# Second attention step: ScalarE writes the comparison of all four column quarters

## The diff under test

`SIGNS` holds, for either step, how many of the four quarters ScalarE compares. For the second step it goes from 3 to 4. The first step keeps 3.

```diff
-SIGNS = (3, 3)
+SIGNS = (3, 4)
```

## The computation

```python
def _top_p_attention(X, W1, W2, W3):
    q = X @ W1.T @ W2.T
    k = X @ W3.T
    logits = q @ k.T / TAU                 # 4096 x 4096
    probs = softmax(logits, axis=-1)
    idx = argsort(-probs, axis=-1)
    sp = take_along_axis(probs, idx, axis=-1)
    cs = cumsum(sp, axis=-1)
    keep_sorted = cs - sp < TOP_P          # 0.9
    mask = zeros(bool).at[rows, idx].set(keep_sorted)
    A = probs * mask
    return A / maximum(A.sum(-1, keepdims=True), 1e-12)
...
for n in range(2):
    A = _top_p_attention(Xa, W1, W2, W3)
    Xf = R @ Xf                            # R: adj + eye, rows normalised
    Xa = A @ Xa
    Z = Z + Xf @ U1[n].T + Xa @ U2[n].T
```

## Where the time went without the edit

| | |
|---|---|
| median of three runs | 3372.28 us (3369.19 to 3374.88) |
| the profiled execution | 3370.25 us, span 3368.5 us |
| mean granted TensorE clock | 0.775 |
| TensorE matmul busy | 1821.2 us (54%) |
| VectorE busy | 2201.6 us (65%) |
| ScalarE busy | 1311.7 us (39%) |
| GpSimd busy | 1301.4 us (39%) |

### One profiled run, no edit

How to read it: one execution, slowest core, us unless ns; L and a number is a source line. 1 busy time by engine, 2 the same in 40 slices (tenths; PEclk the granted TensorE clock), 3 DMA queues, 4 the chain that set the end, 5 groups by cost and what they waited for, 6 DMA issues and landing times. The chain is left out here.

```text
span 3368.5 us, 39729 instructions
## 1 busy us (share of the span) xinstructions
PE 1821.2 (54%) x12781; PEld 1511.6 (45%) x12781; DVE 2201.6 (65%) x5789; ACT 1311.7 (39%) x1934; POOL 1301.4 (39%) x817
## 2 busy tenths in 40 slices
PE   4888200888888877999999998112214110030300
PEld 4787200466666663888888887002113110030200
DVE  4888320688787754888888886188883723646533
ACT  2343000688888863667676665011101100100100
POOL 0000365266666550545454545401111036235073
PEclk9999655899999988999999999556656655565655
DMA  8999210000000002222222231000000112022110
GB/s 322 423 425 423 68 54 1 1 4 4 5 4 4 5 5 76 84 91 92 91 91 93 90 97 56 2 0 2 2 2 27 32 46 68 20 90 73 29 51 26
DMA packets 88583, 259.38 MB, mean 77 GB/s; under 512 B 21392, under 2 KB 48592, under 8 KB 75824
## 3 DMA queue, kind: packets, MB, share of 16 engines
q1 hardware_dynamic: 72496, 230.66, 19.0%
q0 software_dynamic: 15872, 26.12, 2.9%
HBM read 239.26 MB, written 17.47 MB: 76 GB/s over the span
## 5 line engine op out<-in xcount | busy, mean ns | idle before, releaser
L1182 POOL TENSOR_TENSOR l_prob<-l_prob,l_logit 128x1024 f32<-128x1024 f32 x256 | 599.6, 2363 | 736.5 <-ACT l_logit L1201 731.2
L1304 PE MATMUL l_acc_ps<-rows,l_turned 128*128 128x129 f32 x4096 | 571.7, 287 | 50.2 <-ACT l_turned L1210 50.2
L1304 PEld LDWEIGHTS l_acc_ps<-rows,l_turned 128*128 128x128 f32 x4096 | 526.2, 201 | 66.2 <-ACT l_turned L1210 66.1
L1356 DVE MAX8 l_cand<-l_logit 128x8 f32<-128x128 f32 x2048 | 402.4, 276 | 11.0 <-ACT l_logit L1193 4.6
L1210 ACT ACTIVATE l_turned<-l_turn_ps 128x512 f32<-128x512 f32 x512 | 300.6, 602 | 267.0 <-PE l_turn_ps L1293 266.7
L1293 PE MATMUL l_turn_ps<-unit_matrix,l_prob 128*128 128x128 f32 x2048 | 319.0, 286 | 81.3 <-POOL l_prob L1182 77.9
L1293 PEld LDWEIGHTS l_turn_ps<-unit_matrix,l_prob 128*128 128x128 f32 x2048 | 244.5, 146 | 159.8 <-POOL l_prob L1182 113.7
L167 PE MATMUL nb_r_ps<-rows,nb_adj_t 128*128 128x129 f32 x2048 | 257.7, 291 | 100.0 <-DMA nb_adj_t<-adj_tiles 100.0
L167 PEld LDWEIGHTS nb_r_ps<-rows,nb_adj_t 128*128 128x128 f32 x2048 | 252.8, 206 | 104.7 <-issue 53.7
L1220 ACT ACTIVATE l_prob<-l_logit,l_neg_top 128x1024 f32<-128x1024 f32 x256 | 292.8, 1149 | 12.9 <-DVE l_neg_top L1364 12.8
L1280 PE MATMUL l_logit_ps<-k_t,q_t 64*128 64x512 f32 x1024 | 276.0, 637 | 11.6 <-ACT l_logit L1193 8.6
(11 more groups left out here) (325 smaller groups left out, 2923.2 us busy)
## 6 DMA issues: line engine op xcount, KB each, us to landing
adj_rows<-adj SPq DMA_DIRECT2D x32, 2048.0 KB, 19.2
nb_adj_t<-adj_tiles SPq DMA_DIRECT2D x64, 1024.0 KB, 14.7
l_adj_t<-adj_tiles SPq DMA_DIRECT2D x128, 512.0 KB, 3.9
xa_dram<-l_out_tile SPq DMA_DIRECT2D x64, 64.0 KB, 2.1
kv_dram<-kv SPq DMA_DIRECT2D x1, 4096.0 KB, 12.5
hp_dram<-hp SPq DMA_DIRECT2D x1, 2112.0 KB, 9.6
pl_number<-columns SPq DMA_DIRECT2D x1, 2048.0 KB, 8.8
z_dram<-result SPq DMA_DIRECT2D x1, 2048.0 KB, 8.7
```

The source lines that it names most:

```text
L1182: nc.gpsimd.tensor_tensor(p[:, wide(c)], p[:, wide(c)], mask[:, wide(c)], ALU.mult).then_inc(kept_ready, 1)
L1304: last = nc.tensor.matmul(acc_ps[:, :], turned[g % 2][:, a * P:(a + 1) * P], rows[:, 4 * g + a, :], start=(g == 0 and a == 0), stop=(g == ...
L1356: V.max(cand[:, s * G8:(s + 1) * G8], logit[t % 3][:, s * SEG:(s + 1) * SEG])
```

## A guess before measuring

The prediction took TensorE as the second step's limit, waiting on ScalarE's first turned group. About 31 tiles times 1.05 to 1.10 us, 33 to 34 us on 3372.3, gave 3405 us, 8 times in 10 between 3396 and 3411.

## On the chip

The edit cost 1.8% of the run time.

| | before | after |
|---|---|---|
| median | 3372.23 us (3369.19 to 3374.88) | 3432.96 us (3430.67 to 3434.42) |
| ratio | | 1.018, 95% interval 1.0162 to 1.0197 |
| span of the profiled execution | 3368.5 us | 3428.4 us |
| ScalarE busy | 1311.7 us | 1342.3 us |
| GpSimd busy | 1301.4 us | 1211.9 us |

The kernel is 60.7 us slower, outside the range of 3396 to 3411 us. All of it arises in the second step: its first sign starts at 1343.2 us before and at 1343.4 us after, its last at 2085.4 and at 2146.9 us.

A forecast was written before the change was run, and what follows sets the result against it.

The forecast's parts named there:

- where the loop closes: Second step: TensorE waits for ScalarE's copy of the first turned group, 0.85 us late in the tile shown.
- the price of a sign: ScalarE's fourth sign, ahead of that copy, costs 1.10 us, or about 1.05 where its end overlaps the next instruction.
- GpSimd's relief: Second step: dropping GpSimd's comparison of the fourth quarter buys nothing, as its product has six us of slack.
- the step from the wait to the sum: TensorE's wait grows by one sign a tile; about 31 tiles times 1.05 to 1.10 us gives 33 to 34 us.
- the predicted sum: Second step: 33 to 34 us added by the fourth sign over about 31 tiles, on 3372.3 us.

The follow-up runs named there:

- the first filling: Changed kernel plus three TensorE matmuls of 512 columns per tile, result unread, in the wait for ScalarE's first turned group: 3436.09 us, ratio 1.018.

## Review

### Why the prediction was right in its direction and too small

**The main cause of the measured outcome.** The fourth sign stands in the one stretch of ScalarE's order that TensorE waits for. It adds 1.04 us to that wait in every tile, which is 32 us over 31 tiles, and with the idle time that grew from 0.85 to 1.89 us TensorE's granted clock falls to its 1.2 GHz level behind the wait in more than half of the tiles. Each fall costs 1.62 us: 16 of 28 tiles in the middle of the step took 26.58 us or so, with the clock at 0.94 of full speed on average, where the other 12 took 24.96 us at 1.00. These 28 tiles took 55.1 us more than before, which is 28 x 1.04 and 16 x 1.62. The whole step, about 31 tiles, comes by the same rates to an estimate of 32 us for the wait and 29 us (31 x 16/28 x 1.62) for the clock, 61 us together; 60.7 were measured.

**Right: where the loop closes.** The prediction said that ScalarE takes the finished product, works without a gap to the first turned group, and that TensorE waits there. With the fourth sign the wait went from 0.85 to 1.89 us, so nothing in the loop took the delay up, and with the same sign moved to a place where ScalarE itself waits the kernel took 3374.74 us, the time of the kernel before (ratio 1.0, 0.999 to 1.001).

**Right: the price of a sign.** It was put at 1.05 to 1.10 us; three signs in a row take 3.24 us where two take 2.20, so 1.04, the lower end to within 0.01.

**Right: GpSimd's relief buys nothing.** With GpSimd's comparison kept and a useless sign of the same length put on ScalarE at that place, the kernel took 3435.57 us, the same as the changed one within the uncertainty.

**Wrong: the step from the wait to the sum.** "TensorE's wait grows by the same" was right, but the sum of 33 to 34 us (31 tiles times the length of one sign) priced a wait at its own length and took all matmuls behind it at the speed of before. The granted clock of 1.00 was carried over to the changed kernel without a reason, when it had been seen only with a wait of 0.85 us. The second term, some 26 to 29 us, is missing from the sum altogether. It is shown by filling the wait: with two useless matmuls of 1.77 us in it and the work of ScalarE and GpSimd left alone, the granted clock was 1.00, every tile took 24.96 us, and the kernel took 3409.22 us, 34.5 us over the kernel before beside it (ratio 1.0104, 1.0087 to 1.0121). That is close to the predicted sum, in a kernel whose clock did not fall.

On the clock, the Trainium skill, "TensorE: Matmul & The Clock Gate", Part 1, says that the array's clock is gated to 1.2 GHz unless recent activity releases it, and that the windows in which activity is watched run freely, without regard to the kernel. The trace agrees with the first: behind one wait of 1.89 us the clock averages 0.58 over 4.1 us, and 1.00 once TensorE has been busy again. It fits the second: with the same wait of 1.89 us some tiles are hit and others not. That the free running is what selects the tiles is not shown here.

**Not a proportional cost.** A useless sign of half the width made the wait 1.46 us and cost 16.0 us (ratio 1.0045, 1.0028 to 1.0062), with the clock at 1.00 from 1400 to 2050 us and every tile from 1404 to 2067 us of the same length: the delay and nothing more. A useless sign of full width made the wait 1.89 us and cost 59 us, with 16 long tiles again.

**What stays open.** What makes the clock fall in one tile and not in the next is not shown, and the length of that one idle stretch isn't all that decides. With a useless matmul of 256 columns in the wait 1.26 us of it were idle, less than the 1.46 us behind which the clock never fell with the half sign, and still it fell in three tiles of the step. The two kernels differ in the length of a tile (24.96 and 24.54 us) and in what TensorE does ahead of the idle time; no run separates these. Each kernel was profiled in one execution, so how much the number of falls varies from one execution to the next is not known either; the four times of the changed kernel lie within 3.8 us.

### What to carry to other kernels

When an edit lengthens a wait of TensorE, price it twice: once at its own length, and once more for the case in which the granted clock falls behind it and the next matmuls run at the 1.2 GHz level (here 1.04 us and 1.62 us). A granted clock of 1.00 that a trace shows belongs to the idle times of that trace: in this loop it held with a wait of 0.85 us and fell in 16 of 28 tiles with 1.89 us. A range should reach to the case in which it falls. Before an instruction is given to an engine that is off the limit on average, look for the stretch of its order that the limiting engine waits for: the same sign cost 60 us there and nothing that could be measured further down the same pass, where ScalarE itself waited.

### What the runs showed of the hardware that was not expected

- The clock's fall is visible in rates before it is in averages: the mean granted clock of the whole span only went from 0.775 to 0.772, while the single stretches stood at 0.58 against 1.00. Busy time hides it as well, since slow matmuls count as busy: 4.05 of the 4.10 us at 0.58.
- Useless work made the kernel faster. A matmul of 256 columns in each tile, a busy time of 0.70 us, brought the changed kernel from 3432.96 to 3412.04 us (ratio to the kernel before 1.018 and 1.0111).
- Two matmuls of 64 rows in different halves of the array overlapped here; those in the same half did not. A logit step makes two of 512 columns, with rows 0 to 63 and 64 to 127, in 1.13 us; three of the same size all with rows 0 to 63 took 2.84 us, 0.95 each, so that two would have been 1.9 us. The Trainium skill, "TensorEngine Tiling (Array Packing)", section Key Properties, states that the parts into which the array is divided work independently and can run matmuls in parallel; the 1.13 us agree. Reckoning from the pair's time is what oversized the first filling.
